# Issuing the transfers of the softmax maxima's rows from ScalarE instead of SyncE, in a two-layer vision tower kernel

## The chip, the cores and the metric

The kernel runs on the 8 cores of one Trainium2 chip. Each core computes two of the sixteen images on its own (NB = 2), and the cores exchange nothing. The metric is the device time in microseconds (us) of the slowest core. Each core has five engines with a program of their own: TensorE (PE in the rows, with its weight loads as PEld), VectorE (DVE), ScalarE (ACT), GpSimd (POOL) and SyncE (SP), which here issues DMA transfers and nothing else. Each engine runs its program strictly in order and waits on semaphores.

## The reference

Each image passes through an embedding and four layers, and each layer adds its result to the running `h` (1024 tokens of 64 channels). With weights left out of the argument lists:

```
h = _L0_tok_ref(x)                        # patches, DFT, projection
h = h + _L0_attn_ref(_layernorm(h))       # causal attention, 8 heads of 8
h = h + _L0_ffn_ref(_layernorm(h))        # mixture of 16 experts, top 2, layer norm
h = h + _L1_attn_ref(_layernorm(h))       # attention, 4 heads of 16
h = h + _L1_ffn_ref(_layernorm(h))        # slice attention
...
att = jnp.einsum('bhqd,bhkd->bhqk', q, k) * (1.0 / math.sqrt(HD))
...
att = jax.nn.softmax(att, axis=-1)
y = jnp.einsum('bhqk,bhkd->bhqd', att, v)
```

## The kernel before

The phases are called t (embedding), a (first attention), m (experts), c (second attention) and s (slices), and a digit after the letter is the image, so `a1` is the first attention of the second image. What each engine does in which order is written out by hand in five texts (SYNC_ORDER, SCALAR_ORDER, TENSOR_ORDER and so on); `a0.exp.3.0` is one step of such a text. An engine never runs ahead of its text.

**Attention.** The work is cut into units of 4 heads (GH = 4) by 512 queries: 4 units for each image in phase a, 2 in phase c. A unit needs two passes over the scores. First TensorE multiplies queries by keys (line 603, steps `max`) and VectorE takes the maximum over the keys from PSUM (line 751). VectorE then negates these maxima and splits them into three bf16 parts (`mparts`). TensorE transposes the parts (line 612, step `rows`), ScalarE copies them from PSUM into the SBUF tile `mrows` (line 518, step `rows`), and a DMA writes them from `mrows` into three extra rows of the query operand `qs` (line 415, `send_rows`). The second pass (line 651, steps `score`) multiplies keys by these extended queries, so that the maximum is already taken off, and ScalarE does only the exponential (line 534, steps `exp`), followed by the product with the values (line 632, steps `prod`).

In phase a two heads share the 128 rows (PACK = 2), so a unit's rows go out as two transfers of 6 KB each; in phase c as one of 12 KB. That makes 20 transfers in 12 units. The first score of unit k waits for all of them:

```
            if kt == 0 and j == 0:
                pe.wait_ge(mrow_loaded, 16 * PACK * (k + 1))
            if n >= SCORES:
                pe.wait_ge(exp_done, n + 1 - SCORES)
```

There are three score banks (SCORES = 3): score n waits for the exponential n - 3. In the steps' numbers, `score.14.3` waits for `exp.14.0`. The units begin at steps 0, 4, 8 and 16 of phase a, and at 0 and 8 of phase c.

**SyncE's queue.** Its text mixes the sends (steps `rows`) with other transfers: `m0.loads` brings the experts' weights (3 MB in four transfers, lines 893 to 895, behind seven small ones), `a1.stack.1` and `c1.stack.1` write the split queries and keys to DRAM (line 461), and the `fetch` behind each reads them back into `qs` and `ks` (lines 405 and 406). A send waits for ScalarE's copy (`mrow_kept`), and everything behind it in the text waits with it.

Of the kernel before, what the change touches and what calls it, by code (L numbers as in the profile page):

```python
# [315 lines left out]
def attention_phase(nc, ctx, mem, banks, misc, norm, H, name, plan, item, io, h_ready, earlier, banks_free, max_free,  # L316
# [76 lines left out]
    def sync(sp):  # L393
# [14 lines left out]

        def send_rows(k):

            b, h0, qh = units[k]
            sp.wait_ge(mrow_kept, k + 1)
            for a in range(PACK):
                r0, t0, n = 64 * a + 6 * hd, h0 // PACK, GH // PACK
                sp.dma_start(qs[b][r0:r0 + 3, qh, t0:t0 + n], mrows[3 * QT * n * a:3 * QT * n * (a + 1), :])\
                  .then_inc(mrow_loaded, 16)
# [1194 lines left out]
a0.expand.0-2 t1.quarter.3 a0.expand.4-6 a0.rows.0 a0.exp.0.0-3 a0.exp.1.0-3 a0.exp.2.0-3 a0.exp.3.0 a0.rows.1
a0.exp.3.1-3 a1.sq.0 a0.keep.0 a0.exp.4.0-3 a0.exp.5.0 a1.sq.1 a0.exp.5.1-3 a0.exp.6.0-3 a0.rows.2 a0.exp.7.0 a1.xt.0
a0.exp.7.1-2 a1.qk.0 a1.top.0 a0.exp.7.3 a0.exp.8.0-3 a1.xt.1 a0.keep.1 a0.exp.9.0-3 a0.exp.10.0-2 a1.qk.1 a1.top.1
a0.exp.10.3 a0.exp.11.0-3 a0.exp.12.0-3 a0.exp.13.0-3 a0.rows.3 a0.exp.14.0-3 a0.exp.15.0-3 a0.exp.16.0 a0.keep.2
a0.exp.16.1-3 a0.exp.17.0-3 a0.exp.18.0-3 a0.exp.19.0-2 a1.rows.0 a0.exp.19.3 a0.exp.20.0-3 a0.exp.21.0-3
a0.exp.22.0-1 a1.rows.1 a0.exp.22.2-3 a0.exp.23.0-3 a0.keep.3 a1.exp.0.0-3 a1.exp.1.0-3 a1.exp.2.0-3 a1.exp.3.0-1
a0.yt a1.exp.3.2-3 a1.keep.0 a1.exp.4.0-3 a1.exp.5.0-2 a1.rows.2 a1.exp.5.3 a1.exp.6.0-3 m0.sq.0-1 a1.exp.7.0-3
a1.exp.8.0-3 a1.keep.1 a1.exp.9.0-3 a1.exp.10.0-3 a1.exp.11.0-3 a1.exp.12.0-3 a1.exp.13.0-2 a1.rows.3 a1.exp.13.3
a1.exp.14.0-3 m0.turned a1.exp.15.0-3 a1.exp.16.0-3 a1.exp.17.0 a1.keep.2 m0.logits a1.exp.17.1-3 a1.exp.18.0-3 m0.top
a1.exp.19.0-3 a1.exp.20.0-3 a1.exp.21.0-3 a1.exp.22.0-3 m0.gt a1.exp.23.0-3 a1.keep.3 m0.relu.0 a1.yt m0.relu.1-4  # L1620
m1.sq.0 m0.relu.5-6 m1.sq.1 m0.relu.7-12 m1.turned m0.relu.13-15 m1.logits m0.relu.16-19 m1.top m0.relu.20-23 m1.gt
m0.relu.24-31 m0.out m0.ysq.0-1 m1.relu.0-4 c0.sq.0 m1.relu.5-6 c0.xt.0 c0.sq.1 c0.qk.0 c0.top.0 m1.relu.7-13 c0.xt.1
c0.qk.1 c0.top.1 m1.relu.14-23 c0.rows.0 m1.relu.24-31 m1.out c0.exp.0.0-3 m1.ysq.0-1 c0.exp.1.0-3 c0.exp.2.0-3
c0.exp.3.0 c1.sq.0 c0.exp.3.1-3 c0.exp.4.0-1 c1.xt.0 c1.sq.1 c1.qk.0 c1.top.0 c0.exp.4.2-3 c0.exp.5.0-1 c1.xt.1
c0.exp.5.2-3 c0.exp.6.0-2 c1.qk.1 c1.top.1 c0.exp.6.3 c0.exp.7.0-2 c0.rows.1 c0.exp.7.3 c0.keep.0 c0.exp.8.0-3
c0.exp.9.0-3 c0.exp.10.0-3 c0.exp.11.0-3 c0.exp.12.0-3 c0.exp.13.0-3 c0.exp.14.0-3 c0.exp.15.0-1 c1.rows.0
c0.exp.15.2-3 c1.exp.0.0 c0.keep.1 c1.exp.0.1-3 c1.exp.1.0-3 c1.exp.2.0 c0.yt c1.exp.2.1-3 c1.exp.3.0-3 c1.exp.4.0
s0.sq.0 c1.exp.4.1-3 c1.exp.5.0-3 s0.sq.1 c1.exp.6.0-1 c1.rows.1 c1.exp.6.2-3 c1.exp.7.0-3 c1.exp.8.0-3 c1.keep.0
# [410 lines left out]
```

## Time and profile before

| | |
|---|---|
| median of the runs | 459.15 us (458.36 to 459.25, 3 runs) |
| the profiled execution's own time | 458.49 us |
| its span on the slowest core | 456.7 us, 1.8 us less than its time |
| spans of the 8 cores | 451.5 to 456.7 us |
| busy on that core | PE 94%, DVE 69%, ACT 55%, POOL 20% |
| TensorE's granted clock, mean | 0.993 of full speed |

All rows are of core 1, the slowest. A busy TensorE is not one at its peak, because the ends of its pipelined matmuls are modelled. SyncE has no busy time of its own; its DMA issues appear as rows of SPq, and their length is the time for which the issuing engine is held, not the time of the transfer.

### The profile page before, as it was taken

Reading aid. Unit: us, or ns where it says so; the run is one execution under the profiler, and the core shown is the slowest. Engines: PE = TensorE matmul, PEld = TensorE weight load, DVE = VectorE, ACT = ScalarE, POOL = GpSimd, SP = SyncE. Lnnn points to the kernel's source line nnn. Section 1 sums busy time; section 2 is a strip of 40 time slices with the busy share of each in tenths; the row PEclk is TensorE's granted clock in tenths of the full one; section 3 lists DMA queues with packets and bytes.
Section 4 is the critical chain, followed back from the end, with each engine's and each line's share of the span. In section 5 each row is a group of like instructions: output and inputs, shape, how many; then the busy total and the mean of one; then the engine's idle time right before and its main releaser. Section 6 shows DMA issues by size and latency. Waiting matters only on the chain.

```text
span 456.7 us, 7578 instructions; the slowest of 8 cores (451.5 to 456.7 us)
## 1 busy us (share of the span) xinstructions
PE 427.1 (94%) x2784; PEld 180.2 (39%) x2784; DVE 316.8 (69%) x690; ACT 251.6 (55%) x531; POOL 92.3 (20%) x101
## 2 busy tenths in 40 slices
...
DMA packets 18486, 22.96 MB, mean 50 GB/s; under 512 B 7219, under 2 KB 15195, under 8 KB 18194
## 3 DMA queue, kind: packets, MB, share of 16 engines
...
## 4 chain that ended last, share of the span: by engine, by line
PE 67%; DVE 12%; DMA 9%; ACT 5%; SPq 3%; issue 2%; POOL 1%; ACTq 0%; DVEq 0%; POOLq 0%
PE banks L632 10%; PE banks L651 9%; PE banks L603 9%; DVE attn_mxp L751 8%; PE banks L1042 7%; PE banks L1048 7%; DMA attn_ks<-attn_stack 4%; PE banks L221 2%; ACT attn_probs L534 2%; PE banks L1361 2%; DMA attn_stack<-attn_parts 2%; PE banks L1482 2%; PE banks L1347 2%; PE banks L1031 2%; PE banks L1463 2%
## 5 line engine op out<-in xcount | busy, mean ns | idle before, releaser
L751 DVE TENSOR_REDUCE attn_mxp<-banks 128x1 f32<-128x512 f32 (+3 forms) x320 | 174.0, 601 | 24.4 <-PE banks L603 12.1
L534 ACT ACTIVATE attn_probs<-banks 128x512 f32<-128x512 f32 (+3 forms) x320 | 149.6, 536 | 56.5 <-PE banks L632 25.0
L603 PE MATMUL banks<-attn_ks,attn_qs 99*128 99x512 bf16 (+4 forms) x320 | 99.0, 353 | 6.3 <-DMA attn_ks<-attn_stack 2.7
L651 PE MATMUL banks<-attn_qs,attn_ks 99*128 99x512 bf16 (+4 forms) x320 | 92.4, 351 | 5.5 <-DMA attn_qs<-attn_mrows 4.1
L632 PE MATMUL banks<-attn_probs,attn_v 128*32 128x512 f32 (+3 forms) x640 | 72.1, 538 | 0.3 <-ACT attn_probs L534 0.2
L975 ACT ACTIVATE moe_hs<-banks 128x512 f32<-128x512 f32 x64 | 35.3, 594 | 49.0 <-PE banks L1042 46.8
L603 PEld LDWEIGHTS banks<-attn_ks,attn_qs 128*128 128x128 bf16 (+1 forms) x320 | 29.5, 98 | 69.7 <-DVE attn_mxp L751 52.0
L651 PEld LDWEIGHTS banks<-attn_qs,attn_ks 128*128 128x128 bf16 (+1 forms) x320 | 29.7, 98 | 55.7 <-ACT attn_probs L534 35.3
L1139 DVE TENSOR_TENSOR moe_xg<-norm_xt,banks 128x512 f32<-128x512 f32 x32 | 21.9, 684 | 36.0 <-PE banks L1031 34.4
L75 POOL TENSOR_TENSOR norm_stat<-norm_stat,norm_mhalf 128x4 f32<-128x4 f32 x16 | 16.4, 1030 | 127.6 <-DVE norm_stat L63 127.6
L1042 PE MATMUL banks<-moe_xg,moe_w 64*128 64x512 f32 x128 | 36.1, 639 | 1.2 <-ACT moe_hs L975 1.2
L1048 PE MATMUL banks<-moe_hs,moe_w 128*64 128x512 f32 x128 | 33.3, 614 | 0.0
L606 PE MATMUL banks<-attn_mask,identb 128*128 128x128 bf16 x128 | 26.6, 223 | 0.0
L654 PE MATMUL banks<-attn_mask,identb 128*128 128x128 bf16 x128 | 25.7, 221 | 0.0
L1242 POOL TENSOR_TENSOR sl_wn<-sl_es,sl_rs 128x512 f32<-128x512 f32 x16 | 16.6, 1043 | 35.9 <-DVE sl_rs L1498 34.9
L632 PEld LDWEIGHTS banks<-attn_probs,attn_v 128*32 128x32 f32 x640 | 13.8, 108 | 25.4 <-issue 19.1
L75 POOL TENSOR_TENSOR moe_ystat<-moe_ystat,norm_mhalf 128x4 f32<-128x4 f32 x4 | 4.0, 1011 | 84.5 <-DVE moe_ystat L63 84.5
L1559 DVE TENSOR_REDUCE sl_mx<-banks 128x8 f32<-128x512 f32 x16 | 10.9, 681 | 12.3 <-PE banks L1482 12.3
L221 PE MATMUL banks<-tok_x,tok_mw 128*64 128x256 f32 x128 | 14.7, 382 | 0.8 <-DMA tok_x<-tok_x_dram 0.8
L1042 PEld LDWEIGHTS banks<-moe_xg,moe_w 64*128 64x128 f32 x128 | 9.8, 184 | 14.2 <-issue 12.3
L1048 PEld LDWEIGHTS banks<-moe_hs,moe_w 128*64 128x64 f32 x128 | 6.8, 135 | 19.2 <-issue 12.9
L1494 DVE TENSOR_REDUCE sl_rs<-sl_es 128x8 f32<-128x512 f32 x16 | 10.7, 669 | 4.2 <-ACT sl_es L1324 4.1
...
## 6 DMA issues: line engine op xcount, KB each, us to landing
...
tok_x<-tok_x_dram SPq DMA_DIRECT2D x4, 512.0 KB, 12.0
...
attn_stack<-attn_parts SPq DMA_DIRECT2D x11, 128.0 KB, 2.8
...
```

The source lines that it names most:

```text
L221: r = pe.matmul(quarters[64 * k:64 * k + 64, th, nh].rearrange("p n v -> p (n v)"), mw[:, k, j, :], xs[b][:, th, 8 * nh + k:8 * nh + k + 8 ...
L534: act_e.activation(probs[:, GH * slot + j, 0:w], scores_t[:, n % SCORES, 0:w], ACT.Exp, scale=SCALE).then_inc(exp_done, 1)
L603: r = pe.matmul(out[:, 0:w], qs[b][0:K, qt // QT, hh // PACK, P * (qt % QT):P * (qt % QT) + P], ks[b][0:K, kh, hh, 0:w], start=True, stop= ...
L606: r = pe.matmul(out[:, w - P:w], identb[:], mask[:, 0, :], start=False, stop=True)
L632: r = pe.matmul(out_t[32 * j:32 * j + 32, q0 - 512 * qh:512], vv[b][:, kt, h0 + j, :], probs[:, GH * slot + j, 0:w], start=(kt == 0), stop ...
L651: r = pe.matmul(into, ks[b][0:K, kt // 4, h0 + j, P * (kt % 4):P * (kt % 4) + P], qs[b][0:K, qh, (h0 + j) // PACK, q0 - 512 * qh:512], sta ...
L654: r = pe.matmul(into[:, 0:P], identb[:], mask[:, 1, :], start=False, stop=True)
L751: dve.tensor_reduce(mxp[:, k % 4, j, qt % QT, kh:kh + 1], banks[:, plan.bank[n], 0:w], AX.X, ALU.max)\
L975: a.activation(hs[:, n % HS, :], zb(n), ACT.Relu).then_inc(relu_done, 1)
L1042: pe.matmul(zb(2 * n + a), w1[side, arg, :], xg[side, n % XG, :], start=True, stop=True)\
L1048: r = pe.matmul(yb[side, :], w2[:, arg, :], hs[:, (2 * n + a) % HS, :], start=False, stop=(arg == E - 1), skip_group_check=True)
L1139: dve.tensor_tensor(xg[:, n % XG, :], norm.xt[b][:].rearrange("p t q -> p (t q)"), wb, ALU.mult)\
```

## The change

The step that issues a unit's transfers leaves SyncE's text and goes into ScalarE's, right behind the copy that writes `mrows`. It waits on the same semaphore, now signalled by ScalarE itself, and issues the same two (or one) transfers. What is computed stays the same. The four texts of the other engines are unchanged. The core of the diff (the orders are re-wrapped, so one line of each stands for the rest):

```
-            elif what == "rows":
-                send_rows(b * U + arg)
             elif what == "end":
                 sp.wait_ge(mrow_loaded, 16 * PACK * U * NB)
...
+        def send_rows(k):
+
+            b, h0, qh = units[k]
+            act_e.wait_ge(mrow_kept, k + 1)
+            for a in range(PACK):
+                r0, t0, n = 64 * a + 6 * hd, h0 // PACK, GH // PACK
+                act_e.dma_start(qs[b][r0:r0 + 3, qh, t0:t0 + n], mrows[3 * QT * n * a:3 * QT * n * (a + 1), :])\
+                  .then_inc(mrow_loaded, 16)
...
+            elif what == "send":
+                send_rows(b * U + arg)
...
-a0.rows.0 m0.loads a0.rows.1-2 a1.stack.0 a1.fetch.0 c0.loads a0.rows.3 a1.stack.1 a1.fetch.1 a1.rows.0-3 c0.stack.0
+m0.loads a1.stack.0 a1.fetch.0 c0.loads a1.stack.1 a1.fetch.1 c0.stack.0 c0.fetch.0 a0.end c0.stack.1 c0.fetch.1
...
+a0.expand.0-2 t1.quarter.3 a0.expand.4-6 a0.rows.0 a0.send.0 a0.exp.0.0-3 a0.exp.1.0-3 a0.exp.2.0-3 a0.exp.3.0
+a0.rows.1 a0.send.1 a0.exp.3.1-3 a1.sq.0 a0.keep.0 a0.exp.4.0-3 a0.exp.5.0 a1.sq.1 a0.exp.5.1-3 a0.exp.6.0-3 a0.rows.2
```

On SyncE, at the experts' loads of the first image. Before, the sends of units 0 and of 1 and 2 (L415) stand around them:

```order
L405 DMA attn_qs<-attn_stack 48x4x512
L406 DMA attn_ks<-attn_stack 48x4x512
L415 DMA attn_qs<-attn_mrows 3x8x128 x2
L891 DMA moe_gw<-moe_gw_dram 128x32 x2
L891 DMA moe_b2f<-moe_b_dram 128x128
L891 DMA moe_rev<-moe_rev_dram 128x16
L891 DMA moe_gamma<-moe_gamma_dram 128x64
L891 DMA moe_beta<-moe_beta_dram 128x64
L891 DMA moe_whole<-moe_whole_dram 128x128
L893 DMA moe_w<-moe_w_dram 128x2048 x2
L894 DMA moe_w<-moe_w_dram 128x1024
L895 DMA moe_sel<-moe_sel_dram 128x2048
```

In the changed kernel the loads follow the fetch directly, and the stores of the next image's queries and keys (now L450) follow the loads:

```order
L405 DMA attn_qs<-attn_stack 48x4x512
L406 DMA attn_ks<-attn_stack 48x4x512
L891 DMA moe_gw<-moe_gw_dram 128x32 x2
L891 DMA moe_b2f<-moe_b_dram 128x128
L891 DMA moe_rev<-moe_rev_dram 128x16
L891 DMA moe_gamma<-moe_gamma_dram 128x64
L891 DMA moe_beta<-moe_beta_dram 128x64
L891 DMA moe_whole<-moe_whole_dram 128x128
L893 DMA moe_w<-moe_w_dram 128x2048 x2
L894 DMA moe_w<-moe_w_dram 128x1024
L895 DMA moe_sel<-moe_sel_dram 128x2048
L450 DMA attn_stack<-attn_parts 64x3x512
```

On SyncE, further on, before the fetch of the second half of `a1`. Before, the sends of unit 3 stood between the loads of phase c and the stores:

```order
L425 DMA attn_stack<-attn_mfill_dram 2x12x512 x4
L415 DMA attn_qs<-attn_mrows 3x8x128 x2
L461 DMA attn_stack<-attn_parts 64x3x512
L461 DMA attn_stack<-attn_parts 64x2x512
L461 DMA attn_stack<-attn_parts 64x512
```

In the changed kernel the stores follow the loads, and nothing of ScalarE's is waited for:

```order
L416 DMA attn_stack<-attn_mfill_dram 2x12x512 x4
L450 DMA attn_stack<-attn_parts 64x3x512
L450 DMA attn_stack<-attn_parts 64x2x512
L450 DMA attn_stack<-attn_parts 64x512
L405 DMA attn_qs<-attn_stack 48x4x512
```

On ScalarE in the changed kernel, from unit 2 of the first image to unit 3 (L507 is the copy of the rows, L515 the new issues, L532 the exponentials):

```order
L507 ACTIVATE attn_mrows<-banks 48x128
L515 DMA attn_qs<-attn_mrows 3x8x128 x2
L532 ACTIVATE attn_probs<-banks 128x128
L541 ACTIVATE attn_xt<-banks 128x256
L532 ACTIVATE attn_probs<-banks 128x128 x2
L552 ACTIVATE attn_qk<-banks,attn_bqk 128x512
L552 ACTIVATE attn_parts<-banks,attn_bqk 128x512
...
L507 ACTIVATE attn_mrows<-banks 48x128
L515 DMA attn_qs<-attn_mrows 3x8x128 x2
L532 ACTIVATE attn_probs<-banks 128x256 x4
```

The same rows of ScalarE before were these without the two L515 rows; now both issues stand between a copy and the exponentials that TensorE's next scores wait for.

## Rows read from the trace of the kernel before

**Rows 1.** The page, part 1: busy time, share of span, instructions.

```profile
PE 427.1 (94%) x2784; PEld 180.2 (39%) x2784; DVE 316.8 (69%) x690; ACT 251.6 (55%) x531; POOL 92.3 (20%) x101
```

**Rows 2.** Timeline of PE: start, length, line, operands, idle before and its releaser.

```profile
65.10 0.61 PE L651 MATMUL banks<-attn_qs,attn_ks 128*128 128x512 bf16 x1 [4.06 <-DMA attn_qs<-attn_mrows]
```

**Rows 3.** Windows: busy time of each engine, granted clock, DMA share, GB/s.

```profile
60.00:65.00 5.00, 0.96 (x7) 0.52 (x6) 1.61 (x4) 0.33 (x1) 2.42 (x2) 0.99 0.74 230
65.00:70.00 5.00, 4.90 (x33) 3.19 (x34) 3.25 (x10) 2.67 (x5) 2.32 (x3) 0.67 0.00 0
```

**Rows 4.** Timeline of SyncE's queue from 40 to 60 us.

```profile
45.33 1.59 SPq L415 DMA_DIRECT2D attn_qs<-attn_mrows  x2
...
51.58 0.90 SPq L893 DMA_DIRECT2D moe_w<-moe_w_dram  x2
...
52.99 1.19 SPq L895 DMA_DIRECT2D moe_sel<-moe_sel_dram  x1
57.32 1.48 SPq L415 DMA_DIRECT2D attn_qs<-attn_mrows  x2
```

**Rows 5.** The experts' loads: issues to landing; least, median, most of line 893.

```profile
moe_sel<-moe_sel_dram SPq DMA_DIRECT2D x1, 512.0 KB, 12.1
DMA to landing us min/median/max: 6.9/8.7/10.5
```

**Rows 6.** Timeline of VectorE: the last write of h that the loads wait for.

```profile
40.03 0.74 DVE L264 COPY h<-banks 128x256 f32<-128x256 f32 x2
```

**Rows 7.** SyncE's queue later, then the last split of a1's keys on POOL.

```profile
93.71 2.87 SPq L425 DMA_DIRECT2D attn_stack<-attn_mfill_dram  x4
100.11 1.53 SPq L415 DMA_DIRECT2D attn_qs<-attn_mrows  x2
101.68 2.81 SPq L461 DMA_DIRECT2D attn_stack<-attn_parts  x3
...
90.17 1.16 POOL L489 TENSOR_TENSOR attn_parts<-attn_rest,attn_parts 128x512 bf16<-128x512 f32 x1
```

**Rows 8.** Timeline of PE: the wait for the second fetch of a1.

```profile
112.97 0.59 PE L603 MATMUL banks<-attn_ks,attn_qs 128*128 128x512 bf16 x2 [0.78 <-DMA attn_ks<-attn_stack]
```

**Rows 9.** Line 415, all of it: least, median, most of one issue, in ns.

```profile
L415 SPq DMA_DIRECT2D attn_qs<-attn_mrows x20: 698/726/819, 45.3 to 371.4; - x20
```

**Rows 10.** Line 405, all of it, columns as in rows 9.

```profile
L405 SPq DMA_DIRECT2D attn_qs<-attn_stack x10: 289/588/642, 37.7 to 326.1; - x10
```

**Rows 11.** Timeline of ScalarE at units 0, 2 and 3 of a0, and c1's last.

```profile
45.03 0.27 ACT L518 ACTIVATE attn_mrows<-banks 48x128 bf16<-48x128 bf16 x1 [2.19 <-PE banks L612]
48.70 1.57 ACT L534 ACTIVATE attn_probs<-banks 128x512 f32<-128x512 f32 x3 [3.39 <-PE banks L654]
...
75.22 0.26 ACT L534 ACTIVATE attn_probs<-banks 128x128 f32<-128x128 f32 x1
...
99.98 1.36 ACT L534 ACTIVATE attn_probs<-banks 128x256 f32<-128x256 f32 x4
...
371.24 1.07 ACT L534 ACTIVATE attn_probs<-banks 128x512 f32<-128x512 f32 x2
```

**Rows 12.** Timeline of PE: scores that wait for the exponential behind the copy.

```profile
75.93 0.22 PE L651 MATMUL banks<-attn_qs,attn_ks 128*128 128x128 bf16 x1
100.48 0.27 PE L651 MATMUL banks<-attn_qs,attn_ks 128*128 128x256 bf16 x1
```

**Rows 13.** Windows around the moved steps, columns as in rows 3.

```profile
99.00:112.00 13.00, 13.00 (x124) 6.66 (x116) 12.49 (x35) 7.64 (x20) 0.00 (x0) 1.00 0.48 94
150.00:170.00 20.00, 20.00 (x165) 9.44 (x166) 9.99 (x29) 17.17 (x40) 0.00 (x0) 1.00 0.01 2
```

**Rows 14.** The page, part 5: VectorE's maxima, mean ns of one and idle before.

```profile
L751 DVE TENSOR_REDUCE attn_mxp<-banks 128x1 f32<-128x512 f32 (+3 forms) x320 | 174.0, 601 | 24.4 <-PE banks L603 12.1
```

**Rows 15.** Stores of 128 KB: beside POOL's transfers (30 to 37 us), then all.

```profile
attn_stack<-attn_parts SPq DMA_DIRECT2D x1, 128.0 KB, 4.6
attn_stack<-attn_parts SPq DMA_DIRECT2D x11, 128.0 KB, 2.8
```

More of the change, by code:

```diff
@@ L407, in fetch @@
                              k_rows).then_inc(stack_read[b][half], 16)
[L409 to L416, printed above, removed]
         def step(what, b, arg):
@@ L1597 @@
 t0.load t0.x.0-1 t0.ones t1.x.0 a0.loads.0 t1.x.1 a0.loads.1 a0.loads.3 a0.loads.2 a0.stack.1 a0.fill a0.fetch.1
-a0.rows.0 m0.loads a0.rows.1-2 a1.stack.0 a1.fetch.0 c0.loads a0.rows.3 a1.stack.1 a1.fetch.1 a1.rows.0-3 c0.stack.0
-c0.fetch.0 a0.end c0.stack.1 c0.fetch.1 c0.rows.0 s0.loads c1.stack.0 c1.fetch.0 c0.rows.1 c1.stack.1 c1.fetch.1
-c1.rows.0-1 s0.add_h.0-1 s1.add_h.0-1 c0.end s1.finish
+m0.loads a1.stack.0 a1.fetch.0 c0.loads a1.stack.1 a1.fetch.1 c0.stack.0 c0.fetch.0 a0.end c0.stack.1 c0.fetch.1
+s0.loads c1.stack.0 c1.fetch.0 c1.stack.1 c1.fetch.1 s0.add_h.0-1 s1.add_h.0-1 c0.end s1.finish
 """
@@ L1610 @@
 t0.quarter.0-3 a0.sq.0-1 t1.quarter.0 a0.xt.0-1 a0.qk.0 a0.top.0 t1.quarter.1 a0.qk.1 a0.top.1 t1.quarter.2
[L1611 to L1628, printed above, removed]
+a0.expand.0-2 t1.quarter.3 a0.expand.4-6 a0.rows.0 a0.send.0 a0.exp.0.0-3 a0.exp.1.0-3 a0.exp.2.0-3 a0.exp.3.0
@@ new lines @@
+a0.rows.1 a0.send.1 a0.exp.3.1-3 a1.sq.0 a0.keep.0 a0.exp.4.0-3 a0.exp.5.0 a1.sq.1 a0.exp.5.1-3 a0.exp.6.0-3 a0.rows.2
+a0.send.2 a0.exp.7.0 a1.xt.0 a0.exp.7.1-2 a1.qk.0 a1.top.0 a0.exp.7.3 a0.exp.8.0-3 a1.xt.1 a0.keep.1 a0.exp.9.0-3
+a0.exp.10.0-2 a1.qk.1 a1.top.1 a0.exp.10.3 a0.exp.11.0-3 a0.exp.12.0-3 a0.exp.13.0-3 a0.rows.3 a0.send.3 a0.exp.14.0-3
+a0.exp.15.0-3 a0.exp.16.0 a0.keep.2 a0.exp.16.1-3 a0.exp.17.0-3 a0.exp.18.0-3 a0.exp.19.0-2 a1.rows.0 a1.send.0
+a0.exp.19.3 a0.exp.20.0-3 a0.exp.21.0-3 a0.exp.22.0-1 a1.rows.1 a1.send.1 a0.exp.22.2-3 a0.exp.23.0-3 a0.keep.3
@@ new lines @@
+a1.exp.0.0-3 a1.exp.1.0-3 a1.exp.2.0-3 a1.exp.3.0-1 a0.yt a1.exp.3.2-3 a1.keep.0 a1.exp.4.0-3 a1.exp.5.0-2 a1.rows.2
+a1.send.2 a1.exp.5.3 a1.exp.6.0-3 m0.sq.0-1 a1.exp.7.0-3 a1.exp.8.0-3 a1.keep.1 a1.exp.9.0-3 a1.exp.10.0-3
+a1.exp.11.0-3 a1.exp.12.0-3 a1.exp.13.0-2 a1.rows.3 a1.send.3 a1.exp.13.3 a1.exp.14.0-3 m0.turned a1.exp.15.0-3
+a1.exp.16.0-3 a1.exp.17.0 a1.keep.2 m0.logits a1.exp.17.1-3 a1.exp.18.0-3 m0.top a1.exp.19.0-3 a1.exp.20.0-3
+a1.exp.21.0-3 a1.exp.22.0-3 m0.gt a1.exp.23.0-3 a1.keep.3 m0.relu.0 a1.yt m0.relu.1-4 m1.sq.0 m0.relu.5-6 m1.sq.1
@@ new lines @@
+m0.relu.7-12 m1.turned m0.relu.13-15 m1.logits m0.relu.16-19 m1.top m0.relu.20-23 m1.gt m0.relu.24-31 m0.out m0.ysq.0-1
+m1.relu.0-4 c0.sq.0 m1.relu.5-6 c0.xt.0 c0.sq.1 c0.qk.0 c0.top.0 m1.relu.7-13 c0.xt.1 c0.qk.1 c0.top.1 m1.relu.14-23
+c0.rows.0 c0.send.0 m1.relu.24-31 m1.out c0.exp.0.0-3 m1.ysq.0-1 c0.exp.1.0-3 c0.exp.2.0-3 c0.exp.3.0 c1.sq.0
+c0.exp.3.1-3 c0.exp.4.0-1 c1.xt.0 c1.sq.1 c1.qk.0 c1.top.0 c0.exp.4.2-3 c0.exp.5.0-1 c1.xt.1 c0.exp.5.2-3 c0.exp.6.0-2
+c1.qk.1 c1.top.1 c0.exp.6.3 c0.exp.7.0-2 c0.rows.1 c0.send.1 c0.exp.7.3 c0.keep.0 c0.exp.8.0-3 c0.exp.9.0-3
```

3 lines of the change are left out of this document (added).

## Prediction

> **What bounds the kernel now.** I read the page first: TensorE is busy for 94% of the span, ScalarE for 55% [rows 1]. TensorE sets the end, so a change counts by the time for which TensorE stands still, or no longer does. ScalarE's 45% of idle time is no cover by itself, because with three score banks ScalarE is in a tight loop with TensorE in the attention phases. I therefore asked TensorE's waits for every one that ends with a transfer that this change moves, moves past, or lets go earlier, and then walked through ScalarE's timeline at each of the 12 copies.
>
> Of the 12 units one has its rows late. TensorE stands still for 4.06 us until 65.10, so from 61.04, for the rows of unit 1 [rows 2]. SyncE issued them at 57.32, but 3 MB of experts' weights had been issued from 51.58 on in the same queue [rows 4]. The last of them, `moe_sel`, issued at 52.99 [rows 4], takes 12.1 us to land [rows 5], so 65.1, and the rows land with it. The stall also costs clock: between 65 and 70 us the granted clock is 0.67 of full speed [rows 3], a mix of the 2.4 GHz level and the 1.2 GHz level, behind a stretch of 5 us in which TensorE was busy for 0.96 us [rows 3].
>
> A second, smaller wait hangs on the queue's order: TensorE waits 0.78 us for the second fetch of `a1` [rows 8]. POOL has split these keys at 91.33 (90.17 + 1.16), SyncE is through with the loads ahead at 96.58 (93.71 + 2.87), but the sends of unit 3 hold it until 101.64, and only then do the stores go out [rows 7].
>
> **What the change takes away.**
>
> 1. *The wait of 4.06 us.* `m0.loads` no longer stands behind the sends of unit 0. It waits for `h`, which VectorE has written at 40.77 [rows 6], so it starts at about 40.8 instead of behind them at 46.9 (45.33 + 1.59 [rows 4]): 6.1 us earlier. `moe_sel` then lands at about 65.1 - 6.1 = 59.0. ScalarE issues the rows of unit 1 at about the same time as SyncE did, 57.3 to 58.8 [rows 4], and they land at about 60 to 61.5, whether or not they must wait for the weights. ScalarE's three exponentials behind the issue come 1.6 us later, which pushes the products and the copy of unit 0's result by some 0.3 us. I keep 0.5 us of the wait for both: a gain of 3.6 us.
> 2. *The slow clock behind it*: 5 us at 0.67 instead of 1.00 is 5 x 0.33 = 1.65 us of full-speed work [rows 3]. I take 1.6, because TensorE was busy for 4.90 of these 5 us.
> 3. *The fetch of a1's second half.* SyncE starts the stores at 96.6 instead of 101.68 [rows 7], 5 us earlier, far more than the wait: 0.8 us [rows 8].
>
> Together -6.0 us. The other sends leave queue places at which SyncE waited with nothing urgent behind it; in `c0` the send ends at about the moment at which the keys of `c1` are split, so I count nothing.
>
> **What it adds on ScalarE.** The trace shows no DMA issued by ScalarE. The nearest row is the same transfer issued by SyncE: 0.70 to 0.82 us each, 0.73 in the median [rows 9]. The quickest issue of another attention transfer took 0.29 [rows 10]. I take 0.73, since the transfer's shape is the same. ScalarE must first wait for its own copy to be complete, then issue two in phase a: SyncE's pair in unit 3 ran from 100.11 for 1.53 us [rows 7], while ScalarE's next exponential began at 99.98 [rows 11]. It would now begin at about 101.65: the stall S is about 1.6 us in phase a, 0.8 in phase c.
>
> The Trainium skill states in DMA: Bandwidth & Descriptors, section "Issuing engines are not separate DMA queues", that spreading issues over engines saves only the sequencer's own time and that this is usually small against the transfer. Here SyncE's 0.73 us an issue [rows 9] is large against the 0.22 us of a short score [rows 12]; by that rule alone, with an issue that costs nothing on ScalarE, the sum would be -6.0 and the time 452.5.
>
> What S costs TensorE depends on the first score that needs the exponential behind the send. Unit 3 of `a0` is the model: score.14.3 ran at 100.48 [rows 12], 0.1 us behind exp.14.0, the first of the four at 99.98 [rows 11]. With exp.14.0 done at 102.05, the score runs at 102.1: 1.6 us late. In unit 2, exp.7.0 moves from 75.22 [rows 11] to 76.9, and score.7.3, which ran at 75.93 [rows 12], to 77.15: 1.2 us late; the queries' and keys' path of `a1` behind it moves as well, together with TensorE. Worked out in the same way for the others: `a1` units 0 to 3 at 0.6, 1.3, 0.85 and 1.4 us, the last unit of `c1` (exp.6.2 at 371.24 [rows 11]) 0.8. These seven make 7.75 us. Nothing is paid at unit 0 of `a0` (ScalarE idle for 3.39 us before 48.70 [rows 11]), and nothing at the first three units of phase c, where ScalarE has idle time behind the copy or TensorE waits for something later anyway; unit 1 is in item 1.
>
> Is a delay of one score a delay of the end? From 150 to 170 us TensorE is busy throughout and ScalarE for 17.17 of 20 us [rows 13]; neither catches up, so the five later places count in full, 4.95 us. In units 2 and 3 of `a0` VectorE is almost full as well (12.49 of 13 us [rows 13]) and has up to two reductions of 0.6 us [rows 14] queued while TensorE stands; half of the 2.8 us of these two places I take as covered. Sum: 4.95 + 1.4 = +6.35.
>
> **What it adds in the DMA engines.** The rows of unit 0 used to go out at 45.33 into an empty queue, ahead of the weights [rows 4]. Now the first 1 MB transfer goes out at 51.58 - 6.1 = 45.5, at the same time, in the other queue. TensorE's first score of unit 0 ran about 0.5 us ahead of its exponential at 48.70 [rows 11], so at 48.2, and no wait for the rows is recorded. Lower bound: 0. The nearest row of two queues side by side: a 128 KB store of SyncE's takes 4.6 us to land beside POOL's stores, and 2.8 in the median of all [rows 15], so 1.8 us more. Upper bound: the rows wait until the first 1 MB has landed, 6.9 us after its issue [rows 5], so until 52.4: 4.2 us. VectorE's queued maxima cover up to 1.2 us of it. I take +1.0, and keep 0 to 3.0.
>
> **Sum.** -6.0 + 6.35 + 1.0 = +1.35. Against the profiled execution's own 458.49 us that is 459.8. The median of the runs shown is 459.15, 0.66 above that execution; on it the forecast is 460.5 us.
>
> **The rivals.**
>
> - *Faster: ScalarE's issue is short.* The mechanism is only the length of an issue. At 0.29 us [rows 10] S is 0.65: the seven places cost 0.25, 0.65, 0, 0.35, 0, 0.45 and 0.35, with the first two halved 1.6 us. The sum is -6.0 + 1.6 + 1.0 = -3.4: 455.8 us. It decides from about S = 1.2, an issue of 0.55 us, downwards. For it: SyncE issues the experts' weights at 0.45 us each (0.90 for two [rows 4]). Against it: this very transfer never took under 0.70 [rows 9].
> - *Slower by more: the rows of unit 0 are caught behind the weights.* At the upper bound the item is +3.0 instead of +1.0: 462.5 us; caught behind the second 1 MB too, which took up to 10.5 us [rows 5], it is about +7 with the slow clock that a stall of several us brings [rows 3]: 466. For it: these rows of unit 1 did take 7 us behind the weights. Against it: that was in one and the same queue.
>   The Trainium skill's DMA: Bandwidth & Descriptors, section "Queues, rings and completion order", speaks for this rival: engines take turns between queues, but a completion increment lands only after every earlier write of that engine, across its queues. No row before shows it for ScalarE's queue.
> - *No change*: the stalls in phase a are half absorbed throughout (7.75 / 2 = 3.9), with +1.0: -1.1, or gains and costs meet within 0.9 us otherwise.
> - That the change doesn't take the first wait away would need the weights to start no earlier; nothing in SyncE's text or the row of `h` [rows 6] allows that, and I give it nothing of its own.
>
> **How the numbers follow.** What a measurement of this kernel can tell from no change is about 0.2%, 0.9 us. Forecast (slower by 0.9 to 3.5 us): 0.40. Faster: 0.28. Rows caught: 0.17. No change: 0.15. So slower 0.57, within 0.15, faster 0.28. The forecast's own range is 459.5 to 463. The range that holds 8 in 10 reaches from 456.3, most of the faster case, to 465.0, most of the case of caught rows.
>
> **What would show it in the profile after.** The row of L651 near 61 us has no wait for `attn_mrows`, and the windows from 60 to 70 us show TensorE at work at a granted clock of 1.00. SyncE's experts' loads start at 40.8. ScalarE's queue has 20 issues; their mean says at once which rival holds: 0.7 the forecast, 0.3 the faster one. The exponentials behind seven copies come 1.6 (0.8) us later and the score named above directly behind them. The first score of unit 0 comes at 48 to 50 us, or at 52 and later if the rows are caught. I am wrong if ScalarE's issue is short, if TensorE has room to make up for the stalls of `a1`, or if the weights' earlier start costs more at unit 0 than it gives at unit 1.

## The result: 2.9% slower, and the profile after

The changed kernel takes 471.26 us in the median (469.19 to 474.95, 4 runs); the kernel before took 458.75 us beside it (4 runs). The ratio is 1.0288, with a 95% interval of 1.0229 to 1.0348. The forecast was 460.5 us with a range up to 465.0, so the direction was right and the size was not: 12.5 us were lost where 1.35 had been worked out. Some executions, whatever the kernel, are slow (a die's cores show a lower granted clock, or the run is over 1.5% above the kernel's fastest), and no median or ratio here counts them.

The first rows are the page's busy times, the group of the second pass's matmuls and the queue of ScalarE, all of core 0, the slowest; they answer to [rows 1] and [rows 9]. In the last row the three numbers are least, median and most of one issue in ns.

```profile
PE 432.6 (91%) x2784; PEld 180.8 (38%) x2784; DVE 317.3 (67%) x690; ACT 251.6 (53%) x531; POOL 92.6 (20%) x101
...
L651 PE MATMUL banks<-attn_qs,attn_ks 99*128 99x512 bf16 (+4 forms) x320 | 94.3, 354 | 17.2 <-DMA attn_qs<-attn_mrows 8.6
...
L515 ACTq DMA_DIRECT2D attn_qs<-attn_mrows x20: 728/729/1365, 46.1 to 383.3; - x20
```

TensorE has gone from 94% to 91% of a longer span: it stands still more. Half of the 17.2 us of idle time ahead of line 651 is one wait for the rows. And an issue on ScalarE takes 0.729 us, as taken from SyncE (0.726 [rows 9]).

**Where it stands still.** The timeline of TensorE, with the only wait for `attn_mrows` of each core, on core 0 and then on core 1:

```profile
57.76 0.59 PE L651 MATMUL banks<-attn_qs,attn_ks 128*128 128x512 bf16 x1 [8.60 <-DMA attn_qs<-attn_mrows]
```

```profile
54.24 0.59 PE L651 MATMUL banks<-attn_qs,attn_ks 128*128 128x512 bf16 x1 [6.98 <-DMA attn_qs<-attn_mrows]
```

This is the first score of unit 0. The wait near 61 us for the rows of unit 1 [rows 2] is gone, and this one has come in its place, at about twice the length. On the eight cores it is 8.6, 7.0, 8.2, 6.5, 7.9, 7.5, 6.5 and 9.3 us. What goes out around it on core 0, first in ScalarE's timeline, then in SyncE's queue, which answers to [rows 4]:

```profile
45.84 0.27 ACT L507 ACTIVATE attn_mrows<-banks 48x128 bf16<-48x128 bf16 x1 [2.19 <-PE banks L612]
46.15 2.14 ACTq L515 DMA_DIRECT2D attn_qs<-attn_mrows  x2
58.49 1.66 ACT L532 ACTIVATE attn_probs<-banks 128x512 f32<-128x512 f32 x3 [12.38 <-PE banks L654]
```

```profile
41.62 0.83 SPq L891 DMA_DIRECT2D moe_gw<-moe_gw_dram  x2
...
45.38 0.91 SPq L893 DMA_DIRECT2D moe_w<-moe_w_dram  x2
46.33 0.43 SPq L894 DMA_DIRECT2D moe_w<-moe_w_dram  x1
46.81 1.60 SPq L895 DMA_DIRECT2D moe_sel<-moe_sel_dram  x1
```

The reader is to see that the copy of the rows came on time (45.84, against 45.03 on core 1 before [rows 11]) and that the rows were issued at once. But the first weights had been issued 0.8 us ahead of them, in the other queue, and the score could run only 11.6 us later (57.76 - 46.15).

**What the stall costs besides.** Windows of core 0, columns as in [rows 3]:

```profile
50.00:55.00 5.00, 0.00 (x0) 0.00 (x0) 0.43 (x1) 0.00 (x0) 1.01 (x4) 0.76 0.97 286
55.00:60.00 5.00, 2.24 (x9) 1.17 (x10) 0.00 (x0) 1.51 (x3) 3.71 (x3) 0.50 0.55 213
60.00:65.00 5.00, 5.00 (x27) 2.05 (x25) 3.91 (x9) 2.39 (x6) 0.00 (x0) 0.71 0.02 3
65.00:70.00 5.00, 4.91 (x39) 2.01 (x35) 5.00 (x13) 1.74 (x6) 0.00 (x0) 1.00 0.00 0
```

TensorE does nothing from 50 to 55 us while the DMA engines are 97% busy, and the granted clock falls to 0.50, the 1.2 GHz level. It is 0.71 on average from 60 to 65 and 1.00 behind that. In the row before [rows 3] the slow stretch was 5 us at 0.67.

**The stalls on ScalarE.** At unit 3 of `a0`, ScalarE's timeline and then TensorE's, on core 0; the rows answer to [rows 11] and [rows 12]:

```profile
107.17 0.27 ACT L507 ACTIVATE attn_mrows<-banks 48x128 bf16<-48x128 bf16 x1 [2.77 <-PE banks L612]
107.47 1.50 ACTq L515 DMA_DIRECT2D attn_qs<-attn_mrows  x2
109.07 1.21 ACT L532 ACTIVATE attn_probs<-banks 128x256 f32<-128x256 f32 x4 [1.63 <-issue]
```

```profile
109.50 0.28 PE L651 MATMUL banks<-attn_qs,attn_ks 128*128 128x256 bf16 x1 [1.50 <-ACT attn_probs L532]
```

The exponential starts 1.63 us behind the copy, and TensorE waits 1.50 us for it. The waits of TensorE's matmuls and weight loads for the exponentials, in us, times and the longest one, first after, then before:

```profile
PEld banks L651 <- ACT attn_probs L532: 46.5, 87, 1.7
PE banks L651 <- ACT attn_probs L532: 7.8, 10, 1.5
```

```profile
PEld banks L651 <- ACT attn_probs L534: 35.3, 72, 0.8
PE banks L651 <- ACT attn_probs L534: 0.7, 3, 0.3
```

The last unit of `c1` shows the same stall with one issue. On core 0, behind the last copy of the kernel:

```profile
383.01 0.26 ACT L507 ACTIVATE attn_mrows<-banks 48x128 bf16<-48x128 bf16 x1
383.31 0.73 ACTq L515 DMA_DIRECT2D attn_qs<-attn_mrows  x1
384.08 2.06 ACT L532 ACTIVATE attn_probs<-banks 128x512 f32<-128x512 f32 x4 [0.81 <-ACT attn_mrows L507]
```

**The sum, by intervals.** To part these costs I took the time between the copies of the rows of successive units, the median over the 8 cores, from each kernel's timelines of ScalarE; a line of the table that spans several units adds such medians up. A stall behind the last copy lies in none of them, so the last line but one goes on to the last exponential of phase c. In us, e9 and the others being kernels described below:

| from, to | before | after | e3 | e7 | e11 | e9 |
|---|---|---|---|---|---|---|
| `a0` unit 0 to 1 | 12.0 | 21.2 | 12.0 | 12.1 | 12.4 | 12.0 |
| unit 1 to 2 | 18.1 | 13.2 | 17.6 | 17.8 | 13.2 | 12.6 |
| unit 2 to 3 | 24.3 | 25.4 | 26.0 | 25.3 | 25.6 | 24.7 |
| unit 3 to `a1` unit 0 | 15.8 | 16.8 | 16.8 | 16.0 | 16.8 | 15.9 |
| `a1` unit 0 to 3 | 44.6 | 48.5 | 48.2 | 45.9 | 48.5 | 45.2 |
| `a1` unit 3 to `c1`'s last | 209.5 | 210.6 | 210.6 | 209.8 | 210.6 | 209.1 |
| `c1`'s last to the last exponential | 23.2 | 24.0 | 24.0 | 24.0 | 24.0 | 23.2 |
| sum | 347.5 | 359.6 | 355.2 | 350.8 | 351.0 | 342.7 |

The change costs 9.2 us in the first interval, gives back 4.9 in the second, and costs 7.0 in the next four and 0.8 behind the last copy: +12.1. Behind that the time is not steady. From the last exponential to the end most cores take 61.0 us in both kernels, but three cores before took about 62.5 (core 1, the slowest, among them), and core 0 after took 66.1, at a mean granted clock of 0.974 against 0.989 to 0.993 on the others. In 2 of the 4 runs of the changed kernel the slowest core shows this clock; these runs are 14.1 and 16.2 us above the median before, the other two 10.4 and 11.0. On core 0 of the profiled run, span 473.1 against 463.9 to 467.6 on the other seven:

```profile
420.00:425.00 5.00, 4.25 (x12) 1.22 (x8) 1.51 (x4) 1.84 (x4) 2.85 (x3) 0.50 0.00 2
425.00:430.00 5.00, 4.22 (x14) 1.93 (x12) 3.89 (x8) 2.23 (x4) 2.09 (x2) 0.50 0.01 3
```

Core 7 has a granted clock of 1.00 in these windows. It is not the change that does this: e12, in which ScalarE issues nothing, shows one such core too (core 3, 66.2 us). Some of the experiments have one in the profiled run, others none, so sums over them are good to 2 or 3 us, and I go by the intervals where less matters.

### The profile page after: what moved, and what is told of

It reads as the page before. It is cut to its first block, busy times and chain, and to the rows that moved or that the text cites. A ratio compares the mean times of both kernels' runs of the same rounds, so it can differ in the third digit from the quotient of the medians.

```text
span 473.1 us, 7578 instructions; the slowest of 8 cores (463.9 to 473.1 us)
## 1 busy us (share of the span) xinstructions
PE 432.6 (91%) x2784; PEld 180.8 (38%) x2784; DVE 317.3 (67%) x690; ACT 251.6 (53%) x531; POOL 92.6 (20%) x101
## 4 chain that ended last, share of the span: by engine, by line
PE 75%; DVE 9%; ACT 6%; DMA 4%; ACTq 2%; issue 2%; POOL 0%; SPq 0%; DVEq 0%
PE banks L632 12%; PE banks L651 12%; PE banks L603 11%; PE banks L1042 7%; PE banks L1048 7%; DVE attn_mxp L751 5%; ACT attn_probs L532 3%; ACTq L515 2%; PE banks L1361 2%; PE banks L221 2%; PE banks L1482 2%; DMA attn_qs<-attn_mrows 2%; PE banks L1347 2%; DMA tok_x<-tok_x_dram 2%; PE banks L1031 2%
## 5 line engine op out<-in xcount | busy, mean ns | idle before, releaser
L532 ACT ACTIVATE attn_probs<-banks 128x512 f32<-128x512 f32 (+3 forms) x320 | 149.1, 538 | 70.7 <-PE banks L654 26.2
L651 PE MATMUL banks<-attn_qs,attn_ks 99*128 99x512 bf16 (+4 forms) x320 | 94.3, 354 | 17.2 <-DMA attn_qs<-attn_mrows 8.6
L1559 DVE TENSOR_REDUCE sl_mx<-banks 128x8 f32<-128x512 f32 x16 | 10.9, 683 | 14.2 <-PE banks L1482 14.2
L1285 ACT ACTIVATE sl_wt<-banks 128x512 f32<-128x512 f32 x16 | 9.5, 596 | 10.5 <-PE banks L1361 10.4
L1361 PE MATMUL banks<-ident,sl_wn 128*128 128x128 f32 x64 | 12.2, 321 | 2.6 <-ACT sl_wt L1285 2.5
## 6 DMA issues: line engine op xcount, KB each, us to landing
tok_x<-tok_x_dram SPq DMA_DIRECT2D x4, 512.0 KB, 12.1
```

What stands on the lines that cost most here:

```text
L532: act_e.activation(probs[:, GH * slot + j, 0:w], scores_t[:, n % SCORES, 0:w], ACT.Exp, scale=SCALE).then_inc(exp_done, 1)
L651: r = pe.matmul(into, ks[b][0:K, kt // 4, h0 + j, P * (kt % 4):P * (kt % 4) + P], qs[b][0:K, qh, (h0 + j) // PACK, q0 - 512 * qh:512], sta ...
```

## The experiments

Theory: the loss is two separate things. (1) The rows of unit 0 meet the experts' weights in the DMA engines, and a queue of their own does not save them; this costs about twice what is saved at unit 1. (2) The issues hold ScalarE where TensorE has no slack. Rivals: ScalarE's first DMA is slow whatever else moves, or it is only the stalls that cost. All ratios are to the kernel before in the same call, whose median was 459.01 us for e1 to e4, 458.36 for e5 to e8 and 460.06 for e9 to e12.

**e1, unit 0 stays with SyncE.** The other eleven sends are ScalarE's.

```
-m0.loads a1.stack.0 ...
+a0.rows.0 m0.loads a1.stack.0 ...
-... a0.expand.4-6 a0.rows.0 a0.send.0 a0.exp.0.0-3 ...
+... a0.expand.4-6 a0.rows.0 a0.exp.0.0-3 ...
```

> The rows of unit 0 of the first image are issued by SyncE ahead of the experts' loads, as before; all other rows by ScalarE. The loads start at 47 us again and the rows of unit 1 go out at 57 us into ScalarE's queue while the weights move. Theory (a queue of its own does not let the rows pass: the 16 engines have the weights' packets in hand and then take turns one by one): unit 0 waits for nothing, unit 1 still waits 3 to 5 us at about 61 us, and the ScalarE stalls remain: 464 to 467 us. Rival 1 (the queue of its own does let them pass): no wait at unit 1, about 458 to 460 us. Rival 2 (the first DMA on ScalarE's queue is slow by itself): a wait of 7 us or more at unit 1.

466.35 us, ratio 1.0148 (1.0086 to 1.0209). No wait at unit 0. At unit 1, whose rows ScalarE now issues behind 3 MB of weights in the other queue, the waits run from none (core 3) over 0.6 and 1.4 to 4.0 us, where SyncE's own queue had 3.6 to 4.4 before and 1.3 to 4.1 in e3. On core 0:

```profile
66.44 0.61 PE L662 MATMUL banks<-attn_qs,attn_ks 128*128 128x512 bf16 x1 [2.86 <-DMA attn_qs<-attn_mrows]
```

The rows' first packet comes 3.2 to 5.8 us after the start of their issue, against 1.5 in e4. The interval from unit 1 to 2 is 16.3 us, with ScalarE's stall in it, against 17.6 in e3: a queue of its own does help somewhat, near the end of the bulk. It is no way around it.

**e2, only unit 0 is ScalarE's.** SyncE keeps the other eleven, in the order of before.

```
-a0.rows.0 m0.loads a0.rows.1-2 ...
+m0.loads a0.rows.1-2 ...
-... a0.expand.4-6 a0.rows.0 a0.exp.0.0-3 ...
+... a0.expand.4-6 a0.rows.0 a0.send.0 a0.exp.0.0-3 ...
```

> Only the rows of unit 0 are issued by ScalarE, and the experts' loads stand ahead in SyncE's text as in the changed kernel; all other rows by SyncE as before. Theory (unit 0 meets the weights): a wait of 6 to 9 us at the first score of unit 0, none at unit 1, slow clock behind it, no stalls of ScalarE later: 4 to 6 us over before, 463 to 466 us. Rival (the loss is all in the stalls of ScalarE): no more than before, 455 to 459 us.

463.87 us (7 runs), ratio 1.0110 (1.0073 to 1.0147). One moved send out of twelve, with the weights let go ahead of it, costs 5 us. On core 1:

```profile
59.44 0.59 PE L662 MATMUL banks<-attn_qs,attn_ks 128*128 128x512 bf16 x1 [8.48 <-DMA attn_qs<-attn_mrows]
```

There is no wait at unit 1, and the waits at unit 0 are 5.3 to 9.0 us: part (1) by itself.

**e3, units 0 and 1 stay with SyncE** in the order of before (`a0.rows.0 m0.loads a0.rows.1` in SyncE's text, `a0.send.0` and `a0.send.1` out of ScalarE's), so unit 1's wait stays and the later stalls are all there.

> The rows of units 0 and 1 of the first image are issued by SyncE around the loads as before, all others by ScalarE. Only the stalls of ScalarE (10 units) and the earlier fetch of a1 are left. Theory (seven places cost TensorE 7 to 8 us, the fetch gives back 0.8): 464 to 466 us, with the 4 us wait at unit 1 as before. Rival (TensorE makes up for half of it): 461 to 462 us. Rival (the stalls are hidden): 458 us.

467.73 us, ratio 1.0182 (1.0127 to 1.0238), 2 us more than expected; in the profiled run the slowest core is again one with a low mean clock (0.975). By the intervals the stalls, less the 0.8 that the earlier fetch gives back, are 355.2 - 347.5 = 7.7 us. e2 and e3 add up to 4.9 + 8.7 = 13.6 us, against 12.5 for the whole change, and by the intervals to 3.2 + 7.7 = 10.9 against 12.1: the two parts add up, to about 1 us.

**e4, the weights late, sends on ScalarE.** The loads go behind the fetch of `a1`, and the steps of POOL that need them behind `a1.stack.1`. Nothing bulky moves at unit 0. POOL's steps stand there in e5, e8, e9, e11 and e12 too.

```
-m0.loads a1.stack.0 a1.fetch.0 c0.loads a1.stack.1 a1.fetch.1 c0.stack.0 ...
+a1.stack.0 a1.fetch.0 c0.loads a1.stack.1 a1.fetch.1 m0.loads c0.stack.0 ...
```

> The changed kernel with the experts' loads moved behind the second fetch of a1 in SyncE's text, and GpSimd's work on them moved behind its stores of a1. All rows by ScalarE, and no weights move while the rows of units 0 and 1 do. Theory (the weights hold the rows of unit 0): no wait for rows at all; against before minus 5.5 for the wait and its clock, plus 7 for the stalls: 458 to 461 us, 10 us or more under the changed kernel. Rival (ScalarE's first DMA is slow by itself, whatever else moves): the wait of 7 to 9 us at unit 0 stays, 466 us or more.

463.89 us (10 runs), ratio 1.0107 (1.0072 to 1.0143), 3 us above what was expected. The waits at unit 0 are down to 0.3 or 0.4 us. Core 1, ScalarE, TensorE, and then ScalarE's queue in the DMA engines (packets, MB, share) from 48.0 to 48.5 us:

```profile
46.63 1.97 ACTq L515 DMA_DIRECT2D attn_qs<-attn_mrows  x2
```

```profile
49.92 0.38 PE L651 MATMUL banks<-attn_qs,attn_ks 128*128 128x512 bf16 x1 [0.28 <-DMA attn_qs<-attn_mrows]
```

```profile
q10 hardware_dynamic: 27, 0.01, 5.5%
```

The first of the two transfers moves within 1.9 us of the start of the issue, and its 27 packets are through in half a microsecond. So the first DMA of ScalarE is not late by itself; that rival has fallen. Against the sum expected (-5.5 + 7) I was 3.4 us out; by e5, 1.4 of it lies in part (2) and 2.0 in the gain.

**e5, the same with the sends on SyncE.** The kernel before, with the loads moved as in e4.

> The kernel before with only the experts' loads moved behind the second fetch of a1 in SyncE's text, and GpSimd's work on them behind its stores of a1; all rows are issued by SyncE. Theory (the weights in the way of the rows of unit 1 cost 4 us of waiting and 1.5 us of slow clock): 452 to 455 us against 459, no wait for rows. Rival (the later loads or GpSimd's later work run into something else): 457 us or more.

454.83 us (10 runs), ratio 0.9943 (0.9913 to 0.9973), 3.5 us under the kernel before of its call; e4 is 4.9 us above its own, so the sends on ScalarE alone are 8.4 us. Unit 1's wait is gone here too, but the weights now meet the rows of `a1` unit 0, which must have left `mrows` before ScalarE may write them anew. Core 1:

```profile
121.59 0.27 ACT L518 ACTIVATE attn_mrows<-banks 48x128 bf16<-48x128 bf16 x1 [1.92 <-DMA attn_qs<-attn_mrows]
```

Six of the eight cores show this wait, of 0.7 to 2.6 us. The meeting had moved, not gone, and the time came out at the upper end of the 452 to 455 expected.

**e6, weights in pieces of 1 KB** instead of 4 and 8 KB, in the changed kernel. In DRAM the pieces lie with gaps between them, so that they stay apart; what arrives is the same.

```
-sp.dma_start(dst[:], io[key]).then_inc(s_w1, 16)
+sp.dma_start(cut(dst[:], 2), io[key][:, :, 0:256]).then_inc(s_w1, 16)
...
+def cut(x, c):
+    return x.rearrange("p (a c) x -> p a (c x)", c=c)
```

> The changed kernel with the same 3 MB of experts' weights in the same four transfers, but laid out in DRAM so that each moves in pieces of 1 KB instead of 4 and 8 KB. Theory (the engines take turns between the queues piece by piece, with some of the other queue's pieces in hand first): the wait at the first score of unit 0 falls from 6.5 to 9.3 us to 3 us or less, and the time to 463 to 466 us. Rival (a transfer lands only behind all bytes issued before it on those engines): the wait stays at 6 us or more, 469 us or more.

469.45 us, ratio 1.0243 (1.0214 to 1.0271). The waits at unit 0 are 4.0 to 6.0 us instead of 6.5 to 9.3, so neither number came out. What happens is in the packets. Core 1 of the changed kernel, which issued its rows at 44.24, in the windows 48 to 49, 49 to 50 and 52 to 53 us (q1 is SyncE's queue, q10 ScalarE's):

```profile
q1 hardware_dynamic: 54, 0.39, 106.1%
```

```profile
q1 hardware_dynamic: 50, 0.41, 103.2%
q10 hardware_dynamic: 4, 0.00, 0.5%
```

```profile
q1 hardware_dynamic: 93, 0.33, 100.8%
q10 hardware_dynamic: 19, 0.00, 2.1%
```

The same queue later, at unit 1 from 66 to 67 us, with no weights about:

```profile
q10 hardware_dynamic: 27, 0.01, 2.8%
```

And core 1 of e6, rows issued at 45.41, in 49 to 50 and 50 to 51 us:

```profile
q1 hardware_dynamic: 342, 0.34, 102.4%
```

```profile
q1 hardware_dynamic: 290, 0.30, 96.0%
q10 hardware_dynamic: 30, 0.01, 3.2%
```

The delay has two parts. First nothing of the rows moves for 5 us (44.24 to 49.6; in e6 45.41 to 50.4), where it was 1.5 us in e4. Then the 54 packets trickle in between those of the weights: from 49.6 to 53.8 us with pieces of up to 8 KB, but from 50.4 to 51.9 us with pieces of 1 KB. Small pieces shorten the second part and leave the first.

**e10, one MB ahead.** Only the first weights' transfer goes ahead of the rows; SyncE issues the rest when the rows of unit 0 have landed.

```
-m0.loads a1.stack.0 ...
+m0.loads.0 a0.hold.0 m0.loads.1 a1.stack.0 ...
...
+            elif what == "hold":
+                sp.wait_ge(mrow_loaded, 16 * PACK * (b * U + arg + 1))
```

> The changed kernel, but SyncE issues only the seven small loads and the first 1 MB of weights ahead of ScalarE's first send, and the other 2 MB only when the rows of unit 0 have landed. Theory (what the rows wait for is the bytes issued ahead of them, plus taking turns): the wait at the first score of unit 0 falls to 1 to 3 us (6.5 to 9.3 before), 462 to 466 us. Rival (the 5 us between issue and first packet are a fixed cost of a second queue while another one is busy): the wait stays at 4 us or more.

468.68 us, ratio 1.0182 (1.0151 to 1.0214); the waits are 1.2 to 3.5 us, about as expected, but the time is 2.7 us above the highest expected. Core 1, rows issued at 45.54, in 49 to 50 and 50 to 51 us:

```profile
q1 hardware_dynamic: 52, 0.43, 100.5%
```

```profile
q1 hardware_dynamic: 23, 0.08, 20.0%
q10 hardware_dynamic: 18, 0.00, 1.9%
```

The rows move only once the 1 MB is nearly through, then quickly: on core 1 the wait is 3.4 us instead of 7.0. On the eight cores the first packet comes 3.0 to 4.8 us after the start of the issue instead of 4.9 to 6.9, and the 54 packets take 0.3 to 1.5 us instead of 4.1 to 5.3. How much of the bulk is issued around the rows decides, also across queues. The interval from unit 0 to 1 is 15.6 us, 5.6 less than in the changed kernel; the median shows less of it (8.6 us above the kernel before, for 12.5), and I have no row that says why.

**e7, ScalarE issues one of the two transfers.** From unit 2 on each engine sends one half of phase a's rows, ScalarE phase c's; units 0 and 1 stay with SyncE.

```
-            for a in range(PACK):
+            for a in range(PACK) if k < 2 and PACK == 2 else range(1, PACK):
...
+            for a in range(1):
+                act_e.dma_start(...)
```

> SyncE's text as before with the rows of units 0 and 1 of the first image wholly on it; of the other units with two transfers ScalarE issues the first and SyncE the second; the single transfers of phase c are ScalarE's. ScalarE is held for about 0.85 us instead of 1.6 at six places. Theory (each place costs TensorE the hold less a small slack): by the working of the prediction 0.45, 0.85, 0, 0.55, 0.1 and 0.65 us, so 2.6 instead of 7: 461 to 463 us, against 467.7 for both on ScalarE. Rival (what costs is ScalarE's wait for its own copy and for the queue, not the issues): 465 us or more.

463.05 us (4 runs), ratio 1.0082 (1.0055 to 1.0108). By the intervals against e3, which has both issues on ScalarE and none of these rows in SyncE's text, 355.2 - 350.8 = 4.4 of the 7.7 us are gone. A stall is length of issue times number, less the little slack: half of the issues in phase a, and phase c's as they were, cost only 3.3.

**e8, the fetch of `a1` ahead of the rows of unit 3**, on top of e5 (`a1.stack.1 a1.fetch.1 a0.rows.3` in SyncE's text), to remove the second wait [rows 8] without ScalarE.

> As the kernel before with the loads late, and the rows of unit 3 of the first image (still issued by SyncE) moved behind the second fetch of a1, so that this fetch no longer waits for ScalarE's copy. Theory (the fetch was 0.8 us late): 0.5 to 1 us under the kernel with only the loads late, 452 to 454 us. Rival (the wait is covered by others, as the other cores show less of it): no difference that can be told.

458.92 us (10 runs), ratio 1.0002 (0.9969 to 1.0035): missed. Core 1, SyncE's queue and TensorE:

```profile
100.48 1.57 SPq L415 DMA_DIRECT2D attn_qs<-attn_mrows  x2
```

```profile
104.51 1.03 PE L651 MATMUL banks<-attn_qs,attn_ks 128*128 128x512 bf16 x2 [4.55 <-DMA attn_qs<-attn_mrows]
```

The first score of unit 3 comes right behind its rows, which I had placed later; the rows now go out behind four fetches, and TensorE waits 2.6 to 4.6 us. Of two transfers in one queue, the rows are the urgent one.

**e9, the weights at a place where nothing urgent moves**, with the sends on SyncE: `a1.rows.0-1 m0.loads a1.rows.2-3`.

> The kernel before, all rows issued by SyncE, with the experts' loads moved further back, behind the sends of unit 1 of the second image, and GpSimd's work on them behind its stores. No rows go out while the weights move. Theory (each meeting of rows and weights costs what the rows' first score waits): no wait for rows at all, neither at TensorE nor at ScalarE's copy, 451 to 454 us, 1 to 2 us under the kernel with the loads behind the second fetch (455.5). Rival (the later loads make the experts' phase late): the experts' phase starts late, 456 us or more.

455.69 us (5 runs), ratio 0.9899 (0.9872 to 0.9926). No wait for rows is left on any core. TensorE still waits 0.5 to 1.2 us for the second fetch of `a1`, and the time is above the 451 to 454 expected. The rival, a late experts' phase, does not show: from `a1` unit 3 to `c1`'s last it is 209.1 us against 209.5 before. The interval from unit 1 to 2 is 12.6 us instead of 18.1: the wait and the slow clock behind it were worth 5.5 us.

**e11, the same place with the sends on ScalarE**: the changed kernel with `a1.fetch.1 a1.hold.1 m0.loads`. Nothing meets the weights, all stalls are there.

> The changed kernel (all rows issued by ScalarE) with the loads held until the rows of unit 1 of the second image have landed, and GpSimd's work on them later. Against the kernel before with its loads in the same place it differs only in who issues the rows. Theory (the stalls of ScalarE alone, seven places): 7 to 9 us over that kernel, 459 to 462 us, with the copies of units 3 to 7 each 0.8 to 1.8 us later than there, and nothing lost at units 0, 1 and in phase c. Rival (half of the loss at these places came from the weights): 4 us or less over it.

463.27 us, ratio 1.0062 (1.0040 to 1.0084), 7.6 us above e9; 8.3 by the intervals. That is the net price of the issues on ScalarE, with the fetch that they let go earlier already in it.

**e12, e9 with the stores of `a1` ahead of the rows of unit 3** (`a1.stack.1 a0.rows.3 a1.fetch.1`), so that only the cheap half is moved past the rows:

```
-a0.rows.0 m0.loads a0.rows.1-2 a1.stack.0 a1.fetch.0 c0.loads a0.rows.3 a1.stack.1 a1.fetch.1 a1.rows.0-3 ...
+a0.rows.0 a0.rows.1-2 a1.stack.0 a1.fetch.0 c0.loads a1.stack.1 a0.rows.3 a1.fetch.1 a1.rows.0-1 m0.loads a1.rows.2-3 ...
```

> As the kernel with the loads behind unit 1 of the second image, and the stores of the second half of a1 moved ahead of the rows of unit 3 in SyncE's text, where they are ready 5 us earlier; the fetch stays behind these rows. Theory (the fetch was late only because its stores stood behind the rows, and the rows must not be later than before): the wait of 0.5 to 1.1 us for the fetch is gone and no other comes: 0.5 to 1 us under that kernel, 450 to 453 us. Rival (covered elsewhere): no difference that can be told.

453.16 us (452.30 to 456.31, 6 runs), ratio 0.9866 (0.9840 to 0.9893), 2.5 us better than e9 where 0.5 to 1 was expected, and the best of all kernels. By the intervals it is 1.2 us better, 0.8 of it between unit 3 and `a1` unit 0; no row shows where the rest would come from, and the intervals of the two ratios overlap. Core 1, SyncE's queue:

```profile
93.45 1.92 SPq L461 DMA_DIRECT2D attn_stack<-attn_parts  x3
96.26 1.58 SPq L415 DMA_DIRECT2D attn_qs<-attn_mrows  x2
97.95 0.62 SPq L405 DMA_DIRECT2D attn_qs<-attn_stack  x1
...
124.95 0.90 SPq L893 DMA_DIRECT2D moe_w<-moe_w_dram  x2
```

The fetch starts at 97.95, against 102.19 in e9, and TensorE's wait for it is gone on all eight cores. Both waits that the change takes away are gone here too, with ScalarE left alone.

## Why the prediction was wrong, step by step

**The step that failed is "What it adds in the DMA engines".** It took +1.0 us for the rows of unit 0, with 3.0 as the highest. Measured: waits of 6.5 to 9.3 us and a stretch at the 1.2 GHz level behind them, 9.2 us in the interval. Three assumptions in it were wrong. The nearest row I used, 1.8 us more for a store beside POOL's transfers [rows 15], had only small traffic beside it. The weights were to go out as the rows did (45.5 and 45.33); they went 0.8 to 1.3 us ahead on all cores, so that 2 MB stood in front. And my upper bound took the rows as done when the first 1 MB had landed. For their first packet this holds: it came within 0.8 us of that landing on all eight cores. On core 1 the first weights, issued at 43.42, landed 5.6 us later, at 49.0 (the first number; then the median and the most of the three `moe_w` transfers), and the rows' first packet came at 49.6:

```profile
DMA to landing us min/median/max: 5.6/8.0/9.3
```

But then the rows had to share with what followed. All of the loads had been issued within 3 us around the rows (45.38 to 48.41, rows at 46.15, on core 0): 5 us without a packet, then 4 us in turns. The argument against the rival, that [rows 5]'s delay was "in one and the same queue", was the wrong one to weigh: e2 and e10 show the same delay across queues.

**The rival "caught behind the weights" is what happened.** It had 17 in 100. Its +7 for this item, with the second 1 MB and the slow clock, is near the 9.2 measured. Its 466 us holds for that item and no further; the stalls came out higher as well.

The Trainium skill's DMA: Bandwidth & Descriptors, section "Queues, rings and completion order", says that engines take turns between queues and that a completion comes only behind every earlier write of the same engine. The turns are there in the packets of after and e6. But e6's rows had all landed by 52.4 us while weights moved until 57, and they were late because their first packet was, not because a finished transfer was kept from being reported.

**Gains, -6.0.** Right. The loads start at 41.62 on core 0 (40.8 was said for core 1); nothing waits near 61. Interval 1 to 2 gives 4.9 us with ScalarE's stall in it and 5.5 without (e9), for the 5.2 of items 1 and 2. The wait for the second fetch of `a1` has left TensorE's waits (item 3, 0.8); e12, which takes it away without ScalarE, has 15.1 us from unit 3 to `a1` unit 0 where e9 has 15.9.

**The length of an issue, 0.73 us.** Right: 0.729 in the median. The first one on ScalarE takes 1.2 to 1.4 us, which was not foreseen and costs about the 0.3 to 0.4 us of e4's wait, since ScalarE is idle there. The faster rival falls with it: nothing was as short as 0.29. The same page of the Trainium skill, section "Issuing engines are not separate DMA queues", calls the sequencer's own time usually small against the transfer; here it is 8.3 us of the result by the intervals (e11 against e9), and the measurement decides. That section also says that transfers interleave on the same 16 DMA engines whichever engine issued them, and the traces agree: another engine's queue is not another way past the bulk.

**The stalls, 7.75 raw and +6.35 counted.** The mechanism is right, row by row (1.63 us at unit 3 for a forecast of 1.6, and the score directly behind). The sizes: +1.1 at `a0` unit 2 and +0.9 at unit 3, which with the fetch's 0.8 is 1.7, for 1.2 and 1.6: together the 2.8 forecast, so the half of it (1.4) that VectorE's queued maxima were to cover is not covered. The four places of `a1` come to 5.4 us (3.84 in the three intervals from unit 0 to 3 and 1.52 in the one behind) for 4.15. The last unit of `c1` costs 0.8, as forecast: 23.2 us from its copy to the last exponential on all eight cores before, 24.0 on all eight after. The other units of phase c cost nothing, as forecast; the intervals there are 0.4 us shorter in sum. In sum 1.1 + 1.7 + 5.4 = 8.2 us in phase a and 0.8 - 0.4 in phase c, so 8.6 for 6.35: 2.2 us too low.

The arithmetic closes: 1.35 forecast, + 8.5 for the rows of unit 0 and their clock (counted with the gain as 4.3 for -4.2), + 2.2 for the stalls is 12.1 us, as the intervals show. That this is so near the 12.5 of the medians is in part chance, as phase s moves them by more than the difference. What is open: why the first packet of a second queue comes 5 us late, whether its descriptors wait or its packets; the traces show packets, not what precedes them. And why one core loses clock in phase s in some of the runs, of kernels with and without the change; no experiment aimed at it.
